# Four key transfers, a per-unit order in the prologue, and the first token half taken through to its first scores before the second

**Trace summary.** The page is one execution under the profiler, slowest core; times in us unless marked ns, Lnnn a source line. Parts: engine busy times, 40 slices in busy tenths (PEclk is TensorE's granted clock), DMA queues, the critical chain, the costliest instruction groups (busy, mean ns, idle before and its releaser), DMA issues.

```text
span 1211.0 us, 14821 instructions
## 1 busy us (share of the span) xinstructions
PE 934.6 (77%) x4340; PEld 668.5 (55%) x4344; DVE 842.9 (70%) x1775; ACT 559.7 (46%) x1362; POOL 498.7 (41%) x420
## 2 busy tenths in 40 slices
PE   0069999999998999954326668777614999999997
PEld 0047777767776777633114435454412666666676
DVE  7966676776576642356762769999898777777654
ACT  3115655555555556663442332222244555555554
POOL 4545653546364523015451136566421444344200
PEclk9979999999999999985556558989765999999989
DMA  5000010001000003040000010000010000000000
GB/s 199 31 0 14 21 45 14 22 16 38 14 23 22 14 9 126 2 181 1 0 0 27 0 60 15 13 17 11 3 51 23 5 5 4 6 4 2 1 1 35
DMA packets 15634, 32.59 MB, mean 27 GB/s; under 512 B 5984, under 2 KB 9312, under 8 KB 14432
## 3 DMA queue, kind: packets, MB, share of 16 engines
q1 hardware_dynamic: 15584, 31.98, 7.7%
HBM read 30.93 MB, written 1.05 MB: 26 GB/s over the span
## 4 chain that ended last, share of the span: by engine, by line
PE 53%; DVE 19%; issue 12%; POOL 7%; ACT 6%; DVEq 1%; ACTq 1%; DMA 0%; POOLq 0%; SPq 0%
PE ps L1515 9%; PE ps L1692 5%; PE ps L1545 4%; PE ps L1508 4%; PE ps L1727 4%; PE ps L1530 3%; PE ps L1567 3%; PE ps L1548 3%; PE ps L1744 3%; PE ps L1782 3%; PE ps L1832 3%; DVE df L1079 3%; PE ps L1759 2%; PE ps L1556 2%; POOL ish L621 2%
## 5 line engine op out<-in xcount | busy, mean ns | idle before, releaser
L621 POOL TENSOR_TENSOR ish<-ish,tabs 128x512 f32<-128x512 f32 x64 | 82.0, 1281 | 170.9 <-DVE ish L1352 170.9
L1515 PE MATMUL ps<-yhi,whi 128*128 128x512 f32 x192 | 88.8, 462 | 71.5 <-DVE ylo L1111 57.9
L1361 DVE SCALAR_TENSOR_TENSOR acc<-rl,iw,acc 128x128 f32<-128x128 f32 (+1 forms) x128 | 111.2, 925 | 2.9 <-ACT rl L928 2.9
L625 POOL TENSOR_TENSOR iq<-ish,it 128x512 f32<-128x512 f32 x64 | 85.1, 1330 | 7.3 <-POOL ish L621 4.3
L487 POOL TENSOR_TENSOR nf<-nf,nb 128x256 f32<-128x256 f32 x32 | 26.0, 811 | 148.4 <-DVE db L1058 148.4
L928 ACT ACTIVATE rl<-ps 128x384 f32<-128x384 f32 x64 | 31.4, 490 | 116.2 <-PE ps L1702 115.4
L1692 PE MATMUL ps<-qrhi,wihi 128*128 128x512 f32 (+1 forms) x128 | 69.8, 545 | 19.2 <-POOL wilo L607 8.2
L1515 PEld LDWEIGHTS ps<-yhi,whi 128*128 128x128 f32 x192 | 36.7, 191 | 81.5 <-issue 59.8
L968 ACT ACTIVATE p<-ps,negm 128x128 f32<-128x128 f32 (+1 forms) x128 | 52.6, 416 | 62.5 <-DVE negm L1408 62.5
L1116 DVE TENSOR_REDUCE negma<-ps 128x2 f32<-128x512 f32 x32 | 21.9, 684 | 82.5 <-PE ps L1548 82.3
L1515 PE MATMUL ps<-yhi,wlo 128*128 128x512 f32 x192 | 77.0, 401 | 0.0
(11 more groups left out here) (281 smaller groups left out, 2801.6 us busy)
## 6 DMA issues: line engine op xcount, KB each, us to landing
wst<-in_wset SPq DMA_DIRECT2D x16, 384.0 KB, 3.1
hw<-in_hw SPq DMA_DIRECT2D x1, 4608.0 KB, 13.5
ust<-in_w SPq DMA_DIRECT2D x3, 1024.0 KB, 5.0
wvst<-in_wv SPq DMA_DIRECT2D x4, 512.0 KB, 4.0
wo<-in_wo SPq DMA_DIRECT2D x8, 256.0 KB, 2.7
wtern<-in_w SPq DMA_DIRECT2D x2, 1024.0 KB, 6.5
wi<-in_wi SPq DMA_DIRECT2D x16, 128.0 KB, 2.1
kt<-in_kt SPq DMA_DIRECT2D x1, 1024.0 KB, 5.1
```

The lines of the kernel that those rows point to most:

```text
L621: ch.step(gp.tensor_tensor(ish[w][:, :], ish[w][:, :], tab[:, :], ALU.mult))
L625: gp.tensor_tensor(iq[x][:, w * HALF:(w + 1) * HALF], ish[w][:, :], it1[w][:, :], ALU.add).then_inc(q_ready, 1)
L1361: dve.scalar_tensor_tensor(acc[:, tt, 0:width], rl[s][:, cols], wcol, acc[:, tt, 0:width], ALU.mult, ALU.add).then_inc(i_acc, 1)
L1515: last = pe.matmul(out_[:, :], wt[x][:, c, mt * P:(mt + 1) * P], yt[:, c, w * HALF:(w + 1) * HALF], start=(m == 0), stop=(m == 5))
```

**Old kernel.**

- time, median of 3: 1211.96 us (1210.6 to 1215.34)
- time of the profiled execution: 1212.82 us, its span 1211.0 us
- busy: PE, PEld, DVE, ACT, POOL: 77%, 55%, 70%, 46%, 41%
- chain that ended last: PE 53%, DVE 19%, issue 12%, POOL 7%, ACT 6%
- granted TensorE clock, mean: 0.878

**Reference program.**

```python
def _bi_wkv(r, k, v, w, u, time_emb):          # r = x, k = v = fside
    tf = sigmoid(sum(time_emb, axis=-1))[:, None, None]
    decay = exp(-exp(w))[None, :] * (0.5 + 0.5 * tf[:, :, 0])
    ek = exp(minimum(k, 30.0)); ekv = ek * v
    # forward and backward: a = a * decay + ekv_t ; b = b * decay + ek_t
    nf, df = scan(ekv, ek); nb, db = scan(ekv, ek, reverse=True)
    euk = exp(minimum(u + k, 30.0))
    num = nf + nb - ekv + euk * v
    den = df + db - ek + euk
    return sigmoid(r) * (num / maximum(den, 1e-08)) * (0.8 + 0.2 * tf)
x = x + L0_attn(gate(x, k, k, ...), Wq, Wk, Wv, Wo)   # 16 heads, 128 plain + 64 rotary columns for q and k
x = x + L0_ffn(gate2(x, ...))                         # quantised FFN with gelu
x = x + L1_attn(gate3(x, ...))                        # latent attention with a top-k selection
x = x + L1_ffn(gate4(x, ...))                         # ternary FFN with silu
```

**Modification.**

- The keys come in four transfers of 256 KB, one for each unit, the first ahead of the parameters; minimum, exponential and product of the keys go unit by unit.
- The list of VectorE's instructions is reordered: both units of the first half are finished, to `ylo`, after one scan of the third unit; then the fourth unit's scans stand behind the first two rotary read-outs, and negmax and invert of step 0 stand between the last divisions.
- GpSimd takes `split_w(1)` ahead of the second unit; before, it came behind it.
- TensorE projects ten chunks of the first half (rotary ones third and fourth), takes scores(0), and the other half's ten chunks follow in step 0 behind scores(1), the turns and the product with the values. ScalarE's read-outs of these chunks, and VectorE's two, move into step 0 too.
- sigmoid(x) is replaced by tanh(x / 2), with (tanh + 1) in the product and the gate's factor halved (0.1, 0.4); in all four sublayers. The factor is multiplied in with the division's product, in two operations of 256 columns.

```diff
-        FIRST_CHUNKS = ([(n, 0) for n in ("qA", "kA", "qB", "kB")] + [("v", t) for t in range(4)] + [("rq", 0), ("rk", 0)]
+        FIRST_CHUNKS = ([(n, 0) for n in ("qA", "kA", "rq", "rk", "qB", "kB")] + [("v", t) for t in range(4)]
                         + [(n, 1) for n in ("rq", "qA", "rk", "kA", "qB", "kB")] + [("v", t) for t in range(4, NT)])
...
         def _(sp):
+            def keys(gu):
+                bh, c = divmod(gu, KC)
+                cols = slice(bh * HALF, (bh + 1) * HALF)
+                sp.dma_start(kt[:, c, cols], a["kt"][:, c, cols]).then_inc(in_k[gu], 16)
+
+            keys(0)
             sp.dma_start(par[:, :, :], a["par"]).then_inc(in_par, 16)
             sp.dma_start(condb[:, :, :], a["cond"]).then_inc(in_par, 16)
-            sp.dma_start(kt[:, :, :], a["kt"]).then_inc(in_k, 16)
+            for gu in range(1, 2 * KC):
+                keys(gu)
...
# gpsimd
             for gu in range(2 * KC):
                 bh, c = divmod(gu, KC)
+                gp.wait_ge(in_k[gu], 16)
                 gate_adds(gu, 0, True)
                 gate_adds(gu, 1, True)
                 gate_sums(gu, c, bh, True)
                 if gu == 0:
                     split_w(0)
+                    split_w(1)
                     split_wv(0)
-                if gu == 1:
-                    split_w(1)
-            gp.wait_ge(in_tab, 64)
-            for w in range(2):
-                for x in range(2):
-                    rope_sum(0, w, x)
+                if gu == 2:
+                    gp.wait_ge(in_tab, 64)
+                    for x in range(2):
+                        rope_sum(0, 0, x)
+            for x in range(2):
+                rope_sum(0, 1, x)
             split_w(2)
...
# scalar
             gate_exp(0, True)
+            key_exp(1)
             split_w(0)
+            split_w(1)
+            gate_exp(1, True)
             split_wv(0)
-            gate_exp(1, True)
-            split_w(1)
             act.wait_ge(in_x, 16)
-            act.activation(xt[:, :, :], xt[:, :, :], ACT.Sigmoid).then_inc(s_sig, 1)
+            act.activation(xt[:, :, :], xt[:, :, :], ACT.Tanh, scale=0.5).then_inc(s_sig, 1)
+            key_exp(2)
+            gate_exp(2, True)
             upper_y(0)
-            gate_exp(2, True)
             upper_y(1)
+            key_exp(3)
             gate_exp(3, True)
-            for n in range(8):
-                evict(-1, *FIRST_CHUNKS[n])
-            upper_y(2)
-            upper_y(3)
+            for kind, w in FIRST_CHUNKS[:10]:
+                if kind not in ("rq", "rk"):
+                    evict(-1, kind, w)
             for h in range(2):
                 exps(0, h)
-            evict(-1, "qA", 1)
+            upper_y(2)
             for h in range(2):
                 normalise(0, h)
-            for kind in ("kA", "qB", "kB"):
-                evict(-1, kind, 1)
-            for t in range(4, NT):
-                evict(-1, "v", t)
-            split_w(2)
...
                     for h in range(2):
                         turned_copy(t, h)
+                    if t == 0:
+                        upper_y(3)
                     if more:
                         exps(t + 1, 0)
...
                     out_copy(t)
+                    if t == 0:
+                        for kind, w in FIRST_CHUNKS[10:]:
+                            if kind not in ("rq", "rk"):
+                                evict(-1, kind, w)
+                        split_w(2)
...
# scalar, second stage (the third and the last likewise)
             for t in range(NT):
-                act.activation(sga[:, t, :], xtok[:, t, :], ACT.Sigmoid).then_inc(e_sig, 1)
+                act.activation(sga[:, t, :], xtok[:, t, :], ACT.Tanh, scale=0.5).then_inc(e_sig, 1)
...
# vector
+            first_ukmin(0)
+            key_min(1)
+            first_scan(0, 0)
+            first_scan(0, 1)
+            first_dd(0)
+            key_product(1)
+            first_ukmin(1)
+            first_scan(1, 0)
+            first_scan(1, 1)
+            first_dd(1)
+            for j in range(2):
+                first_inverse(0, j)
+            first_y(0)
+            key_min(2)
+            key_min(3)
+            key_product(2)
+            first_ukmin(2)
+            first_scan(2, 0)
+            for j in range(2):
+                first_inverse(1, j)
+            first_y(1)
+            lower_y(0)
+            lower_y(1)
+            first_scan(2, 1)
+            first_dd(2)
+            key_product(3)
+            first_ukmin(3)
+            dve.wait_ge(in_tab, 64)
+            rope_front(-1, "rq", 0)
+            rope_front(-1, "rk", 0)
+            first_scan(3, 0)
+            first_scan(3, 1)
+            first_dd(3)
+            for j in range(2):
+                first_inverse(2, j)
             for h in range(2):
                 negmax(0, h)
-            rope_front(-1, "rq", 1)
-            invert(0, 0)
-            rope_front(-1, "rk", 1)
-            invert(0, 1)
+            first_y(2)
+            first_inverse(3, 0)
+            for h in range(2):
+                invert(0, h)
+            first_inverse(3, 1)
+            first_y(3)
+            lower_y(2)
+            lower_y(3)
...
                     if more:
                         negmax(t + 1, 0)
                         negmax(t + 1, 1)
+                    if t == 0:
+                        for h in range(2):
+                            invert(1, h)
+                        rope_front(-1, "rq", 1)
+                        rope_front(-1, "rk", 1)
...
# tensor
-            for n, (kind, w) in enumerate(FIRST_CHUNKS):
-                pe.wait_ge(s_ylo, KC * (w if kind != "v" else w // 4) + KC)
-                if n == 10:
-                    scores(0)
+            pe.wait_ge(s_ylo, KC)
+            for kind, w in FIRST_CHUNKS[:10]:
                 project(-1, kind, w)
+            scores(0)
...
+                    if t == 0:
+                        pv(t)
+                        pe.wait_ge(s_ylo, 2 * KC)
+                        for kind, w in FIRST_CHUNKS[10:]:
+                            project(-1, kind, w)
```

More of the change, by code:

```diff
@@ L262, in adaln_block @@
         fturn, fproj, fout = ps[0:2], ps[2:4], ps[4:6]
-        in_k, in_x, in_par, in_tab, in_tok = (sem("in_" + n) for n in ("k", "x", "par", "tab", "tok"))
+        in_x, in_par, in_tab, in_tok = (sem("in_" + n) for n in ("x", "par", "tab", "tok"))
+        in_k = [sem(f"in_k{x}") for x in range(2 * KC)]
         in_wo = [sem(f"in_wo{x}") for x in range(2)]
@@ L517, in rope_sum @@
                 gp.tensor_tensor(dst[p % 2][:, cols], dst[p % 2][:, cols], rsh[x][:, :], ALU.add).then_inc(s_rope, 1)
-            gp.wait_ge(in_k, 16)
             for gu in range(2 * KC):
                 bh, c = divmod(gu, KC)
+                gp.wait_ge(in_k[gu], 16)
                 gate_adds(gu, 0, True)
@@ L539, in _ @@
                     if s == 0:
-                        if p < GATED:
-                            if p == 0:
-                                gate_adds(4, 0)
+                        if 0 < p < GATED:
                             gate_adds(4 + 2 * p, 1)
@@ L547, in _ @@
                             split_w(2 * p + 3)
+                        if p == 0:
+                            gate_adds(4, 0)
+                            gate_adds(4, 1)
                     if s == 1:
@@ L672, in _, with key_exp @@
             act.activation(ew[:, :], ew[:, :], ACT.Exp, scale=-1.0).then_inc(s_decay, 1)
+            act.wait_ge(s_kmin, 1)
+            act.activation(ek[:, 0, 0:HALF], ek[:, 0, 0:HALF], ACT.Exp).then_inc(s_ek, 1)
             act.wait_ge(s_tf, 1)
             act.activation(tf[:, :], tf[:, :], ACT.Exp, scale=-1.0).then_inc(s_tf, 1)
-            for c in range(KC):
-                act.wait_ge(s_kmin, c + 1)
-                act.activation(ek[:, c, :], ek[:, c, :], ACT.Exp).then_inc(s_ek, 1)
+            def key_exp(gu):
+                bh, c = divmod(gu, KC)
+                cols = slice(bh * HALF, (bh + 1) * HALF)
+                act.wait_ge(s_kmin, gu + 1)
+                act.activation(ek[:, c, cols], ek[:, c, cols], ACT.Exp).then_inc(s_ek, 1)
             def gate_exp(gu, prologue=False):
@@ L876, in fsteps @@
                 if on(0):
-                    act.activation(fsg[x][:, :], pick(xtok, t, slice(0, C)), ACT.Sigmoid).then_inc(f_sig, 1)
+                    act.activation(fsg[x][:, :], pick(xtok, t, slice(0, C)), ACT.Tanh, scale=0.5).then_inc(f_sig, 1)
                 if on(1):
@@ L1006, in _ @@
                 act.wait_ge(a_x, 4 * (PAIRS - 1) + w + 1)
-                act.activation(jsg[:, 2 * w:2 * w + 2, :], xtok[:, 2 * w:2 * w + 2, :], ACT.Sigmoid).then_inc(j_sig, 1)
+                act.activation(jsg[:, 2 * w:2 * w + 2, :], xtok[:, 2 * w:2 * w + 2, :], ACT.Tanh, scale=0.5).then_inc(j_sig, 1)
             for g in range(4):
@@ L1024, in _, with key_min, key_product @@
             ch = Chain(dve, dch)
-            dve.wait_ge(in_k, 16)
-            for c in range(KC):
```

(66 more changed lines are left out.)

**Forecast.** In the changed stretch a chain through VectorE, GpSimd and ScalarE was taken to bound the kernel, TensorE waiting at its end. 1212.0 us less 9 (step 0) less 1.5 (table loads) gave 1201.5 us, range 1193 to 1207.5.

**After the run.** Change in run time: +0.38%.

Faster was forecast, with 1201.5 us; the kernel became slower. The changed kernel takes 1217.51 us (median of 14 runs, 1213.18 to 1218.93), the kernel before 1212.43 us beside it (14 runs, 1208.61 to 1215.34). The ratio is 1.0038, with a 95% interval of 1.0025 to 1.0051. The profiled execution took 1217.94 us, its span is 1215.9 us; its mean granted clock is 0.884. Three of the 14 executions took only 1213.2 to 1214.0 us, and no trace shows why; the one profiled belongs to the other eleven.

A forecast was written before the change was run, and what follows sets the result against it.

The forecast's parts named there:

- An earlier start: Prologue: first scan at about 8 us, 4 to 5 us earlier; first projection about 49, first scores near 67 us.
- The tanh: Prologue, ScalarE: sharing the exponentials' table saves two loads, 1.3 us each, part of some 4 us with two other savings.
- The size of the lead at the end of step 0: First product with the values and next two rotary projections done at 104 to 106 instead of 114.1 us: 9 us.
- The step that failed: After the prologue: TensorE over 90% busy until about 430 us, so the prologue's gain or loss reaches the end nearly whole.
- The sum: Whole kernel: 1212.0 us less 9 by the end of step 0, less 1.5 for table loads.
- The later stages: Behind the attention: a table load saved at the second stage's start, perhaps one near the last, 1 us or 2.
- the two loads that the prediction named: ScalarE table loads, at the second stage's start and perhaps near the last stage: saving them adds 1 us or 2.
- The way to the other side: Splits and the second half's blocked banks outweigh the early start, step 0 ends 5 us later: 1217 us; slower 0.03.

**Why the prediction was wrong.**

**The main cause of the outcome: the change put the scans and additions of one gate unit behind the next pair's rotary work, where they hold up the steps of the attention.** (A step is one pair of heads on one sequence, counted from 0; the two moves are not in the shortened diff.) The gate unit that comes after the prologue's four, the fifth, needs eight scans on VectorE and four additions on GpSimd. Before, both stood ahead of the next pair's rotary work. The change put both behind it. VectorE then waited 15.30 us with these scans behind the instruction it waited for, ran them afterwards in front of step 2's negmax, and GpSimd's last sum of the unit started 11.4 us behind the point at which ScalarE reads out step 1's turned probabilities, where it had been 3.2. Steps 2 and 3 of the attention took 10.4 us longer (17.02 and 20.61 instead of 11.85 and 15.34 us). With the scans alone put back, step 2 took 11.87 us and step 3 stayed at 22.11; with scans and additions put back the two took 11.86 and 17.42 us, and the kernel 1209.24 us, 0.35% faster than the kernel before instead of 0.38% slower.

**An earlier start: right.** The prediction put the first scan at about 8 us, the first projection at 49 and the first scores at 67; they came at 8.24, 49.54 and 66.94 us; its parts were not run apart. It feared the three weight splits on GpSimd ahead of the second unit's sums, and they are in the trace: a scan that met the split of the value weights took 2.76 us, and the kernel before has the same meeting at the same price. The Trainium skill, "SBUF — State Buffer", section "Who interferes with whom", says that a VectorE instruction with two inputs in SBUF contends with a GpSimd instruction that reads SBUF, for ports that one of them holds as "an exclusive lock". The trace agrees: GpSimd's split ran from 25.14 to 27.86 us, the scan that began at 25.64 ended at 28.40.

**The tanh: right.** It shares the table of the exponentials; ten table loads became five, and the two in the prologue are gone. The Trainium skill, "ScalarE: Activation LUTs", section "Table sets: the hidden batching unit", lists tanh in the set of exp, and the trace shows no load between them.

**The size of the lead at the end of step 0: mis-sized.** The first product with the values and the next two rotary projections were to be done at 104 to 106 instead of 114.1 us, 9 us earlier; they were done at 108.5, 5.6 us earlier. The missing part is a wait that the prediction didn't see: with the second half's projections at the end of step 0, the next pair's projections follow directly, and their weight set's lower part wasn't ready, since ScalarE began the split only behind all read-outs. TensorE waited 3.61 us and ran the next matmuls at 0.63 instead of 0.40 us. With the split alone moved ahead of the last four read-outs, the projections were done at 105.0 us, as forecast, and the kernel took 1212.66 us instead of 1217.51.

**The step that failed: "Behind that TensorE is over 90% busy until about 430 us, so what the prologue loses or saves reaches the end nearly whole."** The sum stopped at the end of step 0 and treated the rest as unchanged. TensorE's busy share says nothing on what the moved instructions wait for, and the diff moved instructions into steps 0 to 3 on three engines. In the sum's own terms: a lead of 5.67 us at step 1, where 9 were forecast; 10.44 us lost in steps 2 and 3 and 3.9 in later steps, where nothing was counted; 3.85 us gained behind the attention, where 1.5 were counted; together 4.8 us slower in the traces, 5.1 in the medians. From step 4 on the statement holds: with everything repaired, the lead is 8.2 us at step 3 and 8.2 us at step 31, the last.

**What was left out: the gate's factor as two operations in the 12 units of the attention stage.** The prediction counted only the operation that the four prologue units save. In steps 3, 11 and 19 this product meets GpSimd's split of the value weights. In steps 11 and 19 TensorE's wait behind it grew from 1.67 to 1.81 us, the granted clock behind it, 1.00 before, fell (a mean of 0.75 and 0.68 over the next two stretches of 3 us in step 11), and each of these two steps took 1.65 us more; with 0.2 us in three others 3.9 us in all. With one operation instead (the factor left out of the later gates) the two steps were back at 15.34 us and the kernel, which so does less than the task needs, took 1212.47 us. The change has a counterpart that was not foreseen either: the later gates no longer read the gate's column, six of their products take 2.10 instead of 2.46 us, and TensorE starts the last stage at 0.40 us a matmul where it had started at 0.63. Put into the kernel before alone, this part of the change took 4.2 us in the attention stage and gave back 3.4 in the later ones: 1212.78 us beside 1213.52, no difference that can be told.

**The later stages: more than forecast.** They gave 3.85 us where 1 to 2 were forecast, 1.3 of it by a table load ahead of the third stage and most of the rest by the dropped column. Neither of the two loads that the prediction named gave anything. The one at the start of the second stage was hidden: the changed kernel is 8.69 us behind both at the last step of the attention and at the first sigmoid or tanh of that stage. So was the one near the end: from the last softmax to the first SiLU it takes 14.70 us with that load and without it, once the column is gone. That this term came out larger than forecast is luck.

**The way to the other side** that the prediction named had nearly the measured time, 1217 us, but not the mechanism: step 0 ended 5.6 us earlier, not 5 us later. The agreement in the time is luck.

With the scans, the additions, the weight split and the single gate operation all repaired, the kernel took 1201.19 us (ratio 0.9903, interval 0.9886 to 0.9920). This kernel leaves out the factor of the later gates, so its time, close as it is to the 1201.5 us of the forecast, does not confirm the forecast. Its lead at the end of the attention, 8.2 us, does not rest on that, since the kernel before doesn't multiply the factor in there either: the early start was worth nearly the 9 us that were forecast. The change lost it in four places: the late weight split, the scans, the additions and the factor in two operations.

**What to carry to other kernels.**

When instructions are moved, follow each of them on its own engine to the next three or four events that stand behind it in that list; a lead on the busiest engine says nothing of them. Two lists can hold the same data one after the other: with one repaired, the second shows itself only as an unchanged step. And compare the steps of a periodic stage one by one between two traces: losses of 1.65 us in 2 of 32 steps are seen there, in shares of busy time they are not.

**What the runs showed of the hardware.**

TensorE's wait behind the gate's transposes, in steps 3, 11 and 19 of all eight kernels, goes with the level of its clock, but not by its length alone. Where it lasted 1.67 or 1.68 us (seven cases) the granted clock stayed at 2.4 GHz. Where it lasted 1.80 to 1.82 us (eleven cases) it fell to 1.2 GHz in nine, in the matmuls behind the wait, at a price of about 1.5 us a case. In two of the eleven it did not fall, with the same wait and the same instructions. And in steps 5, 13 and 21 another wait of TensorE, for a read-out by VectorE, grew from 1.71 to 1.91 us with the gate's factor in two operations, fifteen cases in five kernels, and the clock stayed at 2.4 GHz in all of them; such a step took 0.2 us more:

```profile
169.38 0.50 PE L1584 MATMUL ps<-yhi,whi 128*128 128x512 f32 x1 [1.91 <-DVEq L1126]
169.72 0.40 PE L1584 MATMUL ps<-yhi,wlo 128*128 128x512 f32 x1
```

What decides between the two levels is not shown. In step 11 two VectorE operations of 2.47 us together in place of one of 2.33 us thus took 1.65 us of a step.
